# First query block of a fused decoder layer: ScalarE rounds half 0 ahead of an input copy, and two filler products are dropped

## The chip, the cores and the metric

The kernel runs on 8 cores of one Trainium2 chip, one sequence of the batch on each core, with the same program and no traffic between the cores. The metric is the device time in microseconds of the slowest core, the median of several runs.

## What is computed

The reference is one decoder layer on x of 8 x 512 x 256 with post-layernorm: linear attention, cross attention over a context of the same shape, and a gated feed-forward part. The part around the change is the seam between the first layernorm and the cross attention:

```python
x = layernorm(x + linear_attention(x, ...))          # x1 in the kernel
q = split_heads(x @ Wq.T + bq)                       # 16 heads of 16
k = split_heads(ctx @ Wk.T + bk)
v = split_heads(ctx @ Wv.T + bv)
scores = einsum('bhqd,bhkd->bhqk', q, k) / sqrt(16)
attn = softmax(scores, axis=-1)
out = einsum('bhqk,bhkd->bhqd', attn, v) @ Wo.T + bo
x = layernorm(x + out)
x = layernorm(x + ffn(x, ...))
```

## The kernel before

Each core holds its 512 tokens as 4 tiles of 128 tokens and works through the layer once, in stages that lie one behind the other. Every engine has a program written by hand, in a fixed order, and semaphores join them; there is no scheduler.

**The seam.** The first layernorm gives x1 in four token tiles. ScalarE scales tiles 0 and 1, VectorE tiles 2 and 3. TensorE transposes x1 (`to_halves`, L1104) in two halves of 256 tokens into three PSUM banks: half 0 goes to bank 6, the two feature chunks of half 1 go to banks 7 and 5. Copies bring them to SBUF as `x1T`, which is another name for the tile `xT`: ScalarE copies half 0 and feature chunk 0 of half 1 (L596 is the line of its copy helper), VectorE copies chunk 1 of half 1 (L823). `project_Q(h)` (L1132, four products) then makes the queries of feature chunk 0, for half h, in bank h.

**The split of the queries.** Scores are made in bf16 from operands that were split in three bf16 parts. ScalarE rounds the query block to its high part with the bias (`Q_high`, L640), VectorE takes the rest (L867), rounds that to the middle part (L870) and subtracts for the low part (L872); the semaphores `qhi_ready`, `qmid_ready` and `qlo_ready` count halves. For the first four heads TensorE selects the rows of a head out of the parts by products with 0/1 matrices `pick` (`pick_halves(h, part)`, L1155, two products for each part), which replaces a DMA; ScalarE copies the selection to `QS` (`pick_copy`). All other heads are stacked by DMAs that SyncE issues: `stack_K` (L387) and `stack_Q` (L395), each of 24 and 18 transfers.

**The maxima.** For every head and token tile a score tile of 128 x 512 is made (`max_scores`, L1191), and VectorE takes its negated row maximum (L830), 64 times in the kernel. The first 12 run ahead of everything else. After the first eight, VectorE splits the maxima (L843 to L852), TensorE turns them into rows, and the pairs of the attention begin: scores (L1220), exponential on ScalarE (L679), products with the values (L1232), with further maxima between them, about 44 to 96 us. The layernorm, the gate and the feed-forward part follow.

**The filler products.** `keep_warm(bank, n)` (L1059) issues n products of a zero tile, 128 x 512 in bf16, whose result nobody reads. The change touches the call `keep_warm(3, 2)` at L1275. It stands on TensorE's queue between `project_Q(1)` and the first `pick_halves`.

GpSimd, after its part of the first layernorm, adds a bias to x1 once `qlo_ready` is 2 (L462), waits for the first split of the maxima, and then splits the second feature chunk of the queries (L508 to L512). Later it splits the feed-forward weights as they arrive (L557, L559).

Of the kernel before, what the change touches and what calls it, by code (L numbers as in the profile page):

```python
# [69 lines left out]
def decoder_layer(nc, d):  # L70
# [28 lines left out]
    with ExitStack() as ctx:  # L99
# [3 lines left out]
        def sem(name):  # L103
            return ctx.enter_context(nc.semaphore(name))

        ps = ctx.enter_context(nc.psum_tensor("ps", [P, 8, 512], F32))
# [46 lines left out]
        with ExitStack() as early:  # L153
# [12 lines left out]
            x1T = xT  # L166
# [91 lines left out]
        x1T_done, x1T_act, x1T_dve, x1b_ready = sem("x1T_done"), sem("x1T_act"), sem("x1T_dve"), sem("x1b_ready")  # L258
# [39 lines left out]
        HALF_BANK = (6, 7, 5)  # L298
# [3 lines left out]
        def tokens(h):  # L302
            return slice(h * T // 2, (h + 1) * T // 2)
# [279 lines left out]
        def _(act):  # L583
# [11 lines left out]
            def copy(dst, src):  # L595
                return nc.scalar.activation(dst, src, ACT.Copy)  # L596
# [35 lines left out]
            K_high(1)  # L632
            act.wait_ge(x1T_done, 1)
            copy(x1T[:, :, tokens(0)], ps[:, HALF_BANK[0], :].rearrange("p (c t) -> p c t", c=C)).then_inc(x1T_act, 1)
            act.wait_ge(x1T_done, 2)
            copy(x1T[:, 0, tokens(1)], ps[:, HALF_BANK[1], tokens(0)]).then_inc(x1T_act, 1)

            def Q_high(c, bank, ts, count):
                act.wait_ge(Q_done, count)
                nc.scalar.activation(q_part[0][:, c, ts], ps[:, bank, 0:ts.stop - ts.start], ACT.Identity,  # L640
                                     bias=b_q2[:, c:c + 1]).then_inc(qhi_ready, 1)

            def pick_copy(m):
                act.wait_ge(picked, m + 1)
                if m < 2:
                    copy(QS[0:ROWS, slot(0, 0):slot(0, 1) + 1:C, tokens(m)],
                         ps[0:ROWS, PICK_BANK[m], :].rearrange("p (j t) -> p j t", j=2)).then_inc(pick_ready, 1)
                else:
                    copy(QS[0:ROWS, slot(0, m), :], ps[0:ROWS, PICK_BANK[m], :]).then_inc(pick_ready, 1)
# [5 lines left out]
                                ps[ROWS_AT[a]:ROWS_AT[a] + NSPLIT, RING_BANK["rows", k], 0:T // 2].bitcast(BF16))  # L655
                last.then_inc(rows_ready, 1)

            for h in range(2):
                Q_high(0, h, tokens(h), h + 1)
            pick_copy(0)  # L660
            pick_copy(1)
            Q_high(1, OB, slice(0, T), 3)
# [371 lines left out]
        def _(pe):  # L1034
# [21 lines left out]
            def keep_warm(bank, n):  # L1056

                for _ in range(n):
                    nc.tensor.matmul(ps[:, bank, :], warm[:, 0:P], warm[:, :], start=True, stop=True)  # L1059
# [212 lines left out]
                    last = nc.tensor.transpose(ps[:, LAST_BANK[h], chunk(t)], att2[:, t, chunk(1)], ident[:, :])  # L1272
                last.then_inc(last_aT, 1)

            keep_warm(3, 2)  # L1275
            pe.wait_ge(setup_pool, SETUP_K)
            pe.wait_ge(kr_ready, C)
            for part, ready in enumerate((qhi_ready, qmid_ready, qlo_ready)):
# [230 lines left out]
```

## Time and profile before

| what | value |
|---|---|
| median of 3 runs | 144.08 us (144.0 to 144.29) |
| the profiled execution, its own time | 143.97 us |
| its span on the slowest core (core 4, shown below) | 141.8 us |
| spans of the 8 cores | 140.5 to 141.8 us |
| busy share of the span: TensorE, VectorE, ScalarE, GpSimd | 90%, 70%, 51%, 45% |
| share of the chain that ended last: TensorE, VectorE, ScalarE | 70%, 18%, 5% |

The trace shows one execution. A row of a timeline gives the start, the time covered by the group, the engine, the line, the operation, the tile written and the tiles read, and how many instructions the row merges; in brackets stands how long the engine sat idle before it and what released it. "PE" is TensorE's product, "PEld" its weight load, "DVE" VectorE, "ACT" ScalarE, "POOL" GpSimd, "SPq" the queue from which SyncE issues DMAs. The difference between the profiled execution's own time and its span, 143.97 - 141.8 = 2.2 us, lies outside the first and the last instruction.

### The profile page before, as it was taken

The numbers are of one execution on the slowest core, as the hardware profiler recorded it, in microseconds if no ns is written. First come the engines' busy times: TensorE is split into PE (matmuls) and PEld (weight loads), VectorE is DVE, ScalarE is ACT, GpSimd is POOL, SyncE is SP. The second block draws the span as 40 slices with busy tenths as digits, with TensorE's granted clock in tenths as the row PEclk, the third lists the DMA queues.
The fourth block names the chain that finished last, engine by engine and source line by source line (L and its number), as shares of the span: only waits on it lengthen the run. The fifth ranks groups of instructions, "written<-read, shape, count | busy, mean of one in ns | idle before, by whom it ended". The sixth has DMA issues, their size and how long they took to land.

```text
span 141.8 us, 2171 instructions; the slowest of 8 cores (140.5 to 141.8 us)
## 1 busy us (share of the span) xinstructions
PE 128.2 (90%) x748; PEld 68.9 (49%) x748; DVE 99.2 (70%) x229; ACT 73.0 (51%) x110; POOL 64.3 (45%) x103
## 2 busy tenths in 40 slices
PE   6999999988899999999999999999979989999900
PEld 2234676755436433322332223326549954799900
DVE  2004576976898998989898974582843939999782
ACT  3017604163267789797779776844073026663030
POOL 6899491544709624256570600000245001999230
PEclk9999999999999999999999999999999999999996
DMA  4549940232232321992000000000000000000003
GB/s 123 156 145 227 299 136 0 74 106 82 96 111 99 107 103 27 295 306 34 0 5 0 0 0 0 5 0 0 0 0 5 2 0 0 0 5 0 0 0 148
DMA packets 8968, 9.55 MB, mean 67 GB/s; under 512 B 2237, under 2 KB 7613, under 8 KB 8958
## 3 DMA queue, kind: packets, MB, share of 16 engines
q1 hardware_dynamic: 8526, 9.09, 21.4%
q10 hardware_dynamic: 432, 0.33, 1.0%
q8 instruction: 6, 0.10, 0.3%
q14 instruction: 4, 0.03, 0.1%
HBM read 5.94 MB, written 0.52 MB: 46 GB/s over the span
## 4 chain that ended last, share of the span: by engine, by line
PE 70%; DVE 18%; ACT 5%; issue 3%; POOL 2%; POOLq 1%; DVEq 0%
PE ps L1232 10%; PE ps L1191 8%; PE ps L1363 8%; PE ps L1220 8%; DVE nm L830 7%; PE ps L1385 7%; PE ps L1059 5%; PE ps L1038 3%; PE ps L1044 2%; PE ps L1075 2%; DVE stats L742 2%; PE ps L1126 2%; PE ps L1256 2%; PE ps L1132 2%; PE ps L1375 2%
## 5 line engine op out<-in xcount | busy, mean ns | idle before, releaser
L830 DVE TENSOR_REDUCE nm<-ps 128x1 f32<-128x512 f32 x64 | 40.7, 685 | 5.1 <-PE ps L1191 5.1
L679 ACT ACTIVATE prob<-ps 128x1024 f32<-128x1024 f32 x32 | 32.1, 1022 | 8.8 <-PE ps L1220 8.3
L1191 PE MATMUL ps<-KS,QS 96*128 96x512 bf16 x64 | 21.9, 381 | 1.9 <-ACT QS L596 1.0
L1220 PE MATMUL ps<-QS,KS 99*128 99x512 bf16 x64 | 18.8, 380 | 0.0
L574 POOL TENSOR_TENSOR hid_part<-prob,hid_part 128x512 fp32r<-128x512 f32 x7 | 11.9, 1737 | 11.5 <-ACT hid_part L596 11.5
L1232 PE MATMUL ps<-prob,V 128*32 128x512 f32 x128 | 16.8, 604 | 0.0
L1191 PEld LDWEIGHTS ps<-KS,QS 96*128 96x128 bf16 x64 | 6.1, 96 | 18.3 <-DVE nm L830 12.0
L468 POOL TENSOR_TENSOR rstd<-vareps,half 128x2 f32<-128x2 f32 x4 | 2.8, 695 | 26.0 <-DVE vareps L748 25.9
L1385 PE MATMUL ps<-w_out_part,hid_part 128*128 128x256 f32 x96 | 12.5, 289 | 0.0
L1363 PE MATMUL ps<-x2T_part,w_i_part 128*128 128x256 f32 (+1 forms) x72 | 12.5, 327 | 0.0
L1385 PEld LDWEIGHTS ps<-w_out_part,hid_part 128*128 128x128 f32 x96 | 12.0, 189 | 0.3
L596 ACT ACTIVATE QS<-ps 3x512 bf16<-3x512 bf16 (+1 forms) x18 | 10.6, 587 | 2.7 <-PE ps L1155 1.8
L1059 PE MATMUL ps<-warm 128*128 128x512 bf16 x32 | 10.1, 450 | 1.2 <-DVE warm L735 1.2
L1363 PEld LDWEIGHTS ps<-x2T_part,w_i_part 128*128 128x128 f32 x72 | 10.2, 190 | 1.2 <-issue 0.2
L764 DVE SCALAR_TENSOR_TENSOR qT<-qexp,qT 128x512 f32<-128x512 f32 x2 | 1.4, 685 | 10.6 <-ACT qexp L601 10.6
L1220 PEld LDWEIGHTS ps<-QS,KS 99*128 99x128 bf16 x64 | 5.6, 98 | 6.2 <-issue 2.6
L1010 DVE TENSOR_TENSOR prob<-prob,O 128x512 f32<-128x512 f32 x8 | 7.8, 972 | 0.3
L526 POOL CAST nm_part<-nm 128x8 bf16<-128x8 f32 x6 | 1.1, 191 | 14.3 <-DVE nm L830 14.3
L596 ACT ACTIVATE hid_part<-prob 128x512 fp32r<-128x512 f32 x7 | 4.4, 633 | 4.9 <-PE ps L1385 3.1
L458 POOL MEMSET KS<- 3x8192 bf16 x1 | 6.9, 6919 | 0.1
L596 ACT ACTIVATE attT<-ps 128x512 f32<-128x512 f32 (+1 forms) x6 | 2.9, 490 | 7.3 <-PE ps L1104 5.5
L1059 PEld LDWEIGHTS ps<-warm 128*128 128x128 bf16 x32 | 3.4, 111 | 6.4 <-issue 3.2
(192 smaller groups left out, 212.0 us busy)
## 6 DMA issues: line engine op xcount, KB each, us to landing
KS<-k_part SPq DMA_DIRECT2D x24, 64.0 KB, 2.6
QS<-q_part SPq DMA_DIRECT2D x18, 64.0 KB, 2.6
w_i<-in_ffn_WiT SPq DMA_DIRECT2D x1, 1024.0 KB, 6.8
w_out<-in_ffn_WoT SPq DMA_DIRECT2D x1, 1024.0 KB, 10.3
xT<-in_xT SPq DMA_DIRECT2D x2, 256.0 KB, 4.4
ctxT<-in_ctxT SPq DMA_DIRECT2D x1, 512.0 KB, 4.9
x<-in_x SPq DMA_DIRECT2D x1, 512.0 KB, 8.3
out<-x SPq DMA_DIRECT2D x2, 256.0 KB, 2.1
```

The costliest lines, as they stand in the source:

```text
L458: step(nc.gpsimd.memset(KS[ROWS:MROWS, :, :], 1.0))
L574: nc.gpsimd.tensor_tensor(hid_part[1][:, f % HID, :], hid[:, f, :], hid_part[0][:, f % HID, :].bitcast(F32), ALU.subtract).then_inc(hid_lo, 1)
L596: return nc.scalar.activation(dst, src, ACT.Copy)
L679: nc.scalar.activation(prob[:, u % PROBS, 2 * i:2 * i + 2, :], ps[:, SC[p % 2]:SC[p % 2] + 2, :], ACT.Exp, scale=SCALE).then_inc(exp_done, 1)
L830: nc.vector.reduce_max(nm[:, g % 2, t, j:j + 1], ps[:, RING_BANK["max", n], :], AX_X, negate=True)\
L1010: nc.vector.tensor_tensor(hid[:, f, :], hid[:, f, :], t2[:, f % 2, :], ALU.add).then_inc(h_ready, 1)
L1059: nc.tensor.matmul(ps[:, bank, :], warm[:, 0:P], warm[:, :], start=True, stop=True)
L1191: nc.tensor.matmul(ps[:, bank, :], QS[0:ROWS, slot(g, j), chunk(t)], KS[0:ROWS, slot(g, j), :], start=True, stop=True).then_inc(mx_done, 1)
L1220: last = nc.tensor.matmul(ps[:, SC[p % 2] + a, :], KS[0:MROWS, head, chunk(kt)], QS[0:MROWS, head, :], start=True, stop=True)
L1232: last = nc.tensor.matmul(ps[32 * j:32 * j + 32, VALUE_BANK[g], :], V[:, kt, GH * g + j, :], prob[:, u % PROBS, j, :], start=(kt == 0), st ...
L1363: nc.tensor.matmul(ps[:, f % Z, ts], w_i_part[w][:, c * F + f * P:c * F + (f + 1) * P], x2T_part[a][:, c, ts], start=(n == 0 and c == 0 an ...
L1385: last = nc.tensor.matmul(ps[:, Z + j // 2, (j % 2) * D:(j % 2 + 1) * D], hid_part[a][:, f % HID, chunk(j)], w_out_part[w][:, f * D:(f + 1 ...
```

## The change

Two edits. On ScalarE the high part of half 0 (`Q_high(0, 0, ...)`) stands ahead of the copy of feature chunk 0 of half 1, where it stood behind it. On TensorE the call `keep_warm(3, 2)` is gone. Nothing else differs.

```diff
             copy(x1T[:, :, tokens(0)], ps[:, HALF_BANK[0], :].rearrange("p (c t) -> p c t", c=C)).then_inc(x1T_act, 1)
-            act.wait_ge(x1T_done, 2)
-            copy(x1T[:, 0, tokens(1)], ps[:, HALF_BANK[1], tokens(0)]).then_inc(x1T_act, 1)
-
             def Q_high(c, bank, ts, count):
                 act.wait_ge(Q_done, count)
...
-            for h in range(2):
-                Q_high(0, h, tokens(h), h + 1)
+            Q_high(0, 0, tokens(0), 1)
+            act.wait_ge(x1T_done, 2)
+            copy(x1T[:, 0, tokens(1)], ps[:, HALF_BANK[1], tokens(0)]).then_inc(x1T_act, 1)
+            Q_high(0, 1, tokens(1), 2)
             pick_copy(0)
             pick_copy(1)
...
-            keep_warm(3, 2)
             pe.wait_ge(setup_pool, SETUP_K)
             pe.wait_ge(kr_ready, C)
```

ScalarE before, from the rounding of the second key block to the selections' copies (`xT` is x1T, `q_part` the high part):

```order
L618 ACTIVATE k_part<-ps,cols 128x512 [waits K_done]
L596 ACTIVATE xT<-ps 128x2x256 [waits x1T_done]
L596 ACTIVATE xT<-ps 128x256 [waits x1T_done]
L640 ACTIVATE q_part<-ps,cols 128x256 [waits Q_done] x2
L596 ACTIVATE QS<-ps 96x2x256 [waits picked] x2
```

ScalarE in the changed kernel, the same place (L637 is what L640 was):

```order
L618 ACTIVATE k_part<-ps,cols 128x512 [waits K_done]
L596 ACTIVATE xT<-ps 128x2x256 [waits x1T_done]
L637 ACTIVATE q_part<-ps,cols 128x256 [waits Q_done]
L596 ACTIVATE xT<-ps 128x256 [waits x1T_done]
L637 ACTIVATE q_part<-ps,cols 128x256 [waits Q_done]
L596 ACTIVATE QS<-ps 96x2x256 [waits picked] x2
```

The first of the two roundings moved past one copy; the second keeps its place.

TensorE before, from the second query projection to the first score tile:

```order
L1132 MATMUL ps<-xT,w_q 128x256 [waits x1T_dve,x1T_act]
L1132 MATMUL ps<-xT,w_q 128x256
L1059 MATMUL ps<-warm 128x512 x2
L1155 MATMUL ps<-q_part,pick 96x256 [waits qhi_ready,kr_ready,setup_pool]
L1155 MATMUL ps<-q_part,pick 96x256
L1155 MATMUL ps<-q_part,pick 96x256 [waits qmid_ready]
L1155 MATMUL ps<-q_part,pick 96x256
L1155 MATMUL ps<-q_part,pick 96x256 [waits qlo_ready]
L1155 MATMUL ps<-q_part,pick 96x256
L1155 MATMUL ps<-q_part,pick 96x256 [waits qhi_ready]
L1155 MATMUL ps<-q_part,pick 96x256
L1191 MATMUL ps<-KS,QS 128x512 [waits pick_ready,KS_in0]
```

TensorE in the changed kernel, the head of the same place:

```order
L1131 MATMUL ps<-xT,w_q 128x256 [waits x1T_dve,x1T_act]
L1131 MATMUL ps<-xT,w_q 128x256
L1154 MATMUL ps<-q_part,pick 96x256 [waits qhi_ready,kr_ready,setup_pool]
L1154 MATMUL ps<-q_part,pick 96x256
L1154 MATMUL ps<-q_part,pick 96x256 [waits qmid_ready]
```

The selections follow the projection directly, and everything behind them stands one row earlier.

## Rows read from the trace of the kernel before

**Rows 1.** The page's first line: span of the slowest core.

```profile
span 141.8 us, 2171 instructions; the slowest of 8 cores (140.5 to 141.8 us)
```

**Rows 2.** The chain that ended last, 34 to 42 us: start, us, what.

```profile
34.18 0.43 PE ps L1059 x2
34.61 0.67 PE ps L1155 x6
...
35.31 0.60 ACT QS L596
...
36.46 4.89 DVE nm L830 x8
```

**Rows 3.** Timeline of TensorE around the seam.

```profile
30.90 1.13 PE L1132 MATMUL ps<-xT,w_q 128*128 128x256 f32 x4 [0.69 <-ACT xT L596]
...
33.08 1.10 PE L1132 MATMUL ps<-xT,w_q 128*128 128x256 f32 x4 [0.61 <-DVE xT L823]
34.02 0.59 PE L1059 MATMUL ps<-warm 128*128 128x512 bf16 x2
34.45 1.04 PE L1155 MATMUL ps<-q_part,pick 128*96 128x256 bf16 x8
36.04 0.38 PE L1191 MATMUL ps<-KS,QS 96*128 96x512 bf16 x1 [0.56 <-ACT QS L596]
```

**Rows 4.** Timeline of ScalarE around the seam.

```profile
32.51 0.38 ACT L596 ACTIVATE xT<-ps 128x256 f32<-128x256 f32 x1 [1.66 <-PE ps L1104]
32.79 0.47 ACT L640 ACTIVATE q_part<-ps,cols 128x256 bf16<-128x256 f32 x1
34.22 0.47 ACT L640 ACTIVATE q_part<-ps,cols 128x256 bf16<-128x256 f32 x1 [0.96 <-PE ps L1132]
```

**Rows 5.** Timeline of VectorE around the seam.

```profile
32.51 0.42 DVE L823 COPY xT<-ps 128x256 f32<-128x256 f32 x1 [0.85 <-PE ps L1104]
33.29 0.48 DVE L867 SCALAR_TENSOR_TENSOR qexp<-ps,cols,q_part 128x256 f32<-128x256 f32 x1 [0.36 <-ACT q_part L640]
33.81 0.29 DVE L870 CAST q_part<-qexp 128x256 bf16<-128x256 f32 x1
34.13 0.42 DVE L872 TENSOR_TENSOR q_part<-qexp,q_part 128x256 bf16<-128x256 f32 x1
...
35.57 0.42 DVE L872 TENSOR_TENSOR q_part<-qexp,q_part 128x256 bf16<-128x256 f32 x1
```

**Rows 6.** SyncE's DMA issues: timeline, and a page line (KB each, us to landing).

```profile
24.70 12.38 SPq L387 DMA_DIRECT2D KS<-k_part  x18
37.13 3.78 SPq L395 DMA_DIRECT2D QS<-q_part  x6
...
QS<-q_part SPq DMA_DIRECT2D x18, 64.0 KB, 2.6
```

**Rows 7.** Timeline of GpSimd: the bias on x1, and where weights arrive.

```profile
36.17 2.77 POOL L462 TENSOR_TENSOR x1b<-x,rows 128x256 f32<-128x256 f32 x4 [2.53 <-DVE q_part L872]
...
47.70 0.19 POOL L526 CAST nm_part<-nm 128x8 bf16<-128x8 f32 x1 [1.04 <-DVE nm L830]
...
61.06 0.61 POOL L557 CAST w_i_part<-w_i 128x512 fp32r<-128x512 f32 x1 [1.54 <-DMA w_i<-in_ffn_WiT]
...
64.60 0.19 POOL L526 CAST nm_part<-nm 128x8 bf16<-128x8 f32 x1 [1.58 <-DVE nm L830]
```

**Rows 8.** Windows: busy us of PE, PEld, DVE, ACT, POOL; granted clock, DMA share, GB/s.

```profile
30.00:36.00 6.00, 4.19 (x24) 2.95 (x22) 4.27 (x10) 2.66 (x6) 2.55 (x5) 1.00 0.29 93
36.00:42.00 6.00, 5.76 (x24) 2.71 (x24) 5.41 (x12) 2.81 (x5) 2.77 (x4) 1.00 0.30 103
...
140.00:142.00 2.00, 0.00 (x0) 0.00 (x0) 0.00 (x0) 0.00 (x0) 0.00 (x0) 0.50 0.34 131
```

**Rows 9.** Timeline of TensorE on core 4: its first products.

```profile
1.25 4.02 PE L1059 MATMUL ps<-warm 128*128 128x512 bf16 x9 [1.25 <-DVE warm L735]
...
6.81 1.47 PE L1059 MATMUL ps<-warm 128*128 128x512 bf16 x6
```

## The prediction

> **What bounds the kernel now.** I read the chain of waits first, since the change touches one seam of some 4 us and all that counts is what ends last there. Between 34 and 41 us the chain [rows 2] runs without a gap through the two filler products (34.18, 0.43 us), six selection products (34.61, 0.67), ScalarE's copy of the selection (35.31, 0.60), the first score tile (36.04 in [rows 3]) and then eight row maxima on VectorE back to back (36.46, 4.89). So the filler products are on the path, not beside it: they sit at the head of the queue while the selections behind them wait their turn. The reader should see in the timelines of the three engines [rows 3 to 5] which other condition would stop the selections if the filler were not there.
>
> The selections need, in this order, the high, the middle and the low part of half 0. The high part was rounded by ScalarE at 32.79 [rows 4], directly behind its copy of 32.51. But its input was complete long before: the first query projection began at 30.90 and ended 1.13 us later, at 32.03 [rows 3]. ScalarE's copy was queued ahead of the rounding and waited for the transposes until 32.51. VectorE took the rest at 33.29, the middle part at 33.81 and the low part at 34.13, done at 34.55 [rows 5]. Selections of 128x256 are issued every 0.11 us (six from 34.45, while the last needs 0.27 to end; 0.67 in all on the chain), so the low part's pair is due at 34.45 + 4 x 0.11 = 34.89, later than 34.55 by 0.34. That slack is smaller than the filler's 0.43: with the filler gone and ScalarE's order kept, the low part would end the wait instead, and the whole 0.43 would not come.
>
> **The change part by part.**
>
> *Filler removed.* Two products, 0.43 us by the chain, issued 34.02 to 34.45 [rows 2, 3]. Without them the selections can be issued from 34.02 if their parts are there; the low part's pair would be due at 34.02 + 0.44 = 34.46.
>
> *High part moved on ScalarE.* Nothing is added; one instruction of 0.47 us goes ahead of one of 0.38 us. It can start when the projection has ended, 32.03, plus the 0.04 us that lie between the end of the second projection (33.08 + 1.10 = 34.18) and its rounding (34.22): 32.07, not 32.79. How long does it keep the engine? The copy and the rounding behind it started 0.28 us apart although the copy lasts 0.38, so about 0.1 us of an instruction overlaps with the next; the rounding then blocks the engine for some 0.37 us, to 32.44. The copy starts at 32.51 as before. Bound from the other side: with no overlap at all it ends at 32.54, and the copy starts 0.03 us late and ends at 32.92; VectorE's copy of the other chunk ends at 32.51 + 0.42 = 32.93 and is what releases the second projection [rows 3, 5]. Cost of the move: 0 as forecast, 0.03 at most if the end times of the products are modelled right. Nobody else waits behind that copy on ScalarE until 34.22.
>
> *VectorE.* It is in order, and its own copy ends at 32.93, so the rest of half 0 starts there and not at once: 32.93 instead of 33.29, 0.36 us earlier. The two steps behind keep their distances of 0.52 and 0.32: the low part starts at 33.77 and is done at 34.19. The selections' need of 34.46 is met with 0.27 us to spare. The same check for the others: high part done 32.54, middle part 33.45 + 0.29 = 33.74, both before 34.02.
>
> *The path after that.* The last selection of half 0 ends at 34.61 + 0.67 - 0.43 = 34.85. ScalarE is free: its second rounding began at 34.22 and lasts 0.47, to 34.69. The copy of the selection starts at 34.88, 0.43 earlier. The first score tile follows at 36.04 - 0.43 = 35.61. Between them stand two selections of half 1 that need the high part of half 1, at 34.69; they fit before 35.61. VectorE's first maximum is then due at 36.46 - 0.43 = 36.03. VectorE is busy with the low part of half 1 until 35.57 + 0.42 = 35.99 [rows 5]; this half is not earlier at all, because the second projection is not. It is just free, with 0.04 us left. That is what is late next: a larger gain at this place would have been cut off by it. TensorE's selections of the middle and low parts of half 1 stand behind the first and the second tile, now from 35.83 and about 36.26, and the low part is there at 35.99.
>
> *Is the 0.43 kept to the end?* From there the eight maxima are a solid block of VectorE work, and behind them the chain is TensorE and VectorE to the end, each released by the other. What could hold it is work at a fixed time. SyncE issues its first 18 transfers without a pause from 24.70 to 37.08 and then six of the queries from 37.13 [rows 6]: they don't move, being bound by issuing and not by the query parts. They are issued by 40.91, and with 2.6 us from issue to landing [rows 6] they are there at 43.5. The 17th tile, which needs them, comes when sixteen maxima are done, about 47.7 [rows 7]; 4 us to spare, 0.4 less than before. GpSimd's bias on x1 waits for the low part of half 1 and stays at 36.17, ending 38.94, well ahead of the first split of the maxima past 41 us. The weights arrive at 61.06 from a DMA that does not move; their first splitting ends near 63, ahead of the split of maxima that comes at 64.60 and now at 64.17 [rows 7]. I find no fixed event with less than 0.43 us of slack, so I keep the whole.
>
> Sum: -0.43 (filler) + 0 (move; 0 to +0.03) + 0 (downstream; 0 to +0.43 if something fixed absorbs it) = -0.43 us. Against the profiled execution, span 141.8 [rows 1] and own time 143.97, that gives 141.4 and 143.54. That execution lies 0.11 under the median, so for the median I expect 144.08 - 0.43 = **143.65 us**, a change of -0.30%. A measurement of this kernel can tell about 0.2%, or 0.29 us, from no change, so the gain is a little above what can be seen.
>
> **The clock.** The granted clock is 1.00 (2.4 GHz) in 30 to 36 us, where TensorE is busy for 4.19 of 6 us, and again in 36 to 42; it is 0.50 (1.2 GHz) only at the very end, in 140 to 142, with the engine idle since its last product [rows 8]. After the change the idle gaps of 0.69, 0.61 and 0.56 us in that stretch are the same [rows 3]; there is only 0.43 us less work between them. So I take no clock cost. In the Trainium skill, "TensorE: Matmul & The Clock Gate", the section on psum-queue depth-cycling speaks against this: there, frequent short idling between groups of products was enough for the clock to swing between half and full. This trace does not bear it out so far, with three such gaps in 6 us at 1.00; by it the clock could fall here, which is rival C.
>
> **The rivals.**
>
> A. *The gain is partly lost at the seam.* If the rounding holds ScalarE longer, or the waits on three semaphores at the first selection, until now hidden behind the filler, cost TensorE time once they stand open, the path starts 0.05 to 0.3 us later. For it: the margins are thin, 0.04 us on VectorE and on ScalarE. Against: none of the margins is negative, and a satisfied wait leaves no mark on the queue of rows 3. Were the reordering to have no effect, the low part would be ready at 34.55 and the last pair end near 34.99, a gain of about 0.3 instead of 0.43. This gives 143.75 to 144.0; I take 143.85.
>
> B. *The gain is swallowed later.* Another core or a fixed transfer sets the end, and the time stays at 144.08. For it: the metric is the slowest of eight cores, whose spans differ by 1.3 us [rows 1] from their start alone. Against: nothing in the sum above depends on when a core started, so all should gain.
>
> C. *Slower: the clock falls.* With less work between three gaps, TensorE drops to 1.2 GHz somewhere in 34 to 40 us. Price: the first nine filler products, of 128x512, took 4.02 us, six later ones 1.47 [rows 9]; less the 0.38 of a single one's length, that is 3.64 / 8 = 0.46 us from start to start against 1.09 / 5 = 0.22. Work at the lower level takes twice its time. In 36 to 42 us the engine is busy for 5.76 of 6 us [rows 8], so hardly any cover is there. I price it as a fall over about 4 us, as long as those first nine took: it loses up to 2.0 us of work, less about 0.4 that was waiting on VectorE; at the low end, a fall of 1 us loses 0.5, which about cancels the gain. Net of the gain: 144.08 - 0.43 + 1.6 = 145.25. It decides from a fall of some 1.5 us upward, on any one core. Against it: the clock of 1.00 over the same three gaps [rows 3, 8].
>
> That the change does not do what it says is excluded by the order of the instructions on both engines.
>
> **How the numbers follow.** Forecast 0.68; A 0.15; B 0.10; C 0.07. The forecast lies 0.14 us beyond the bound of 0.29; with runs that scatter by 0.1 to 0.2 us (144.0 to 144.29) about 0.57 of its 0.68 shows as faster. A puts 0.04 there and the rest within, B all but 0.02 within, C lies on the slow side, as do 0.01 of the others. Faster 0.62, same 0.29, slower 0.09. The range reaches from the forecast less the scatter, 143.35, to B with its scatter, 144.2, and leaves out C and the tails.
>
> **What the new profile would show.** ScalarE's first rounding near 32.1 and its copy still at 32.5; the second projection at 33.08 with VectorE's copy as releaser; selections from 34.02, the first score tile at 35.6, the first maximum at 36.0, the eighth's end at 40.9; every later row 0.4 earlier, the clock at 1.00 until TensorE is done. Times are relative to the start of the half: loads at the start may shift a core as a whole, so the distance from the first projection (30.90) to the first maximum is the test: 5.56 us before, 5.13 after. It is wrong if the second projection moves, if the first selections wait for the low part, if a gap opens ahead of tile 4 or tile 16, or if a window past 34 us shows 0.50.

## The result, and the profile after

| | before | changed |
|---|---|---|
| median of 15 runs | 144.10 us (143.41 to 144.29) | 143.68 us (143.26 to 144.04) |
| ratio to before | | 0.9972, 95% interval 0.996 to 0.9984 |
| span of the slowest core | 141.8 us | 141.6 us |
| spans of the 8 cores | 140.5 to 141.8 us | 139.9 to 141.6 us |

The kernel got 0.28% faster, 0.40 us by the ratio, and the interval (0.23 to 0.58 us) excludes zero. 143.65 had been forecast. That the two medians lie within 0.03 us is luck, since the runs tell the gain to no better than about 0.17 us either way. The span alone would tell little, as cores start at different times; the profiled core is now core 1. So all comparisons below go by distances within a core, from the start of the first query projection.

The chain that ended last in the changed kernel, over the same stretch as [rows 2]; start, us, what:

```profile
33.26 1.12 PE ps L1131 x4
...
34.40 0.49 ACT q_part L637
...
34.91 0.50 DVE qexp L866
...
35.43 0.31 DVE q_part L869
...
35.76 0.42 DVE q_part L871
...
36.20 4.88 DVE nm L829 x8
```

The filler and the six selections are gone from it. As the page draws it, it now runs through the split of half 1 on ScalarE and VectorE to the first maximum; TensorE's path ends only 0.01 us before that, and an experiment below shows that TensorE's path is the one that decides. TensorE's timeline in the changed kernel answers to [rows 3]:

```profile
31.08 1.13 PE L1131 MATMUL ps<-xT,w_q 128*128 128x256 f32 x4 [0.69 <-ACT xT L596]
...
33.26 1.10 PE L1131 MATMUL ps<-xT,w_q 128*128 128x256 f32 x4 [0.61 <-DVE xT L822]
34.20 1.15 PE L1154 MATMUL ps<-q_part,pick 128*96 128x256 bf16 x8
35.79 0.38 PE L1190 MATMUL ps<-KS,QS 96*128 96x512 bf16 x1 [0.44 <-ACT QS L596]
```

ScalarE's, to [rows 4], and VectorE's, to [rows 5]:

```profile
32.25 0.48 ACT L637 ACTIVATE q_part<-ps,cols 128x256 bf16<-128x256 f32 x1 [1.22 <-PE ps L1131]
32.69 0.39 ACT L596 ACTIVATE xT<-ps 128x256 f32<-128x256 f32 x1
34.40 0.48 ACT L637 ACTIVATE q_part<-ps,cols 128x256 bf16<-128x256 f32 x1 [1.33 <-PE ps L1131]
35.05 0.59 ACT L596 ACTIVATE QS<-ps 96x512 bf16<-96x512 f32 x1 [0.18 <-PE ps L1154]
...
32.69 0.42 DVE L822 COPY xT<-ps 128x256 f32<-128x256 f32 x1 [0.86 <-PE ps L1103]
33.03 0.47 DVE L866 SCALAR_TENSOR_TENSOR qexp<-ps,cols,q_part 128x256 f32<-128x256 f32 x1
33.54 0.42 DVE L869 CAST q_part<-qexp 128x256 bf16<-128x256 f32 x1
34.00 0.43 DVE L871 TENSOR_TENSOR q_part<-qexp,q_part 128x256 bf16<-128x256 f32 x1
```

From the first projection: second projection 33.26 - 31.08 = 2.18 us (33.08 - 30.90 = 2.18 before); the high part 1.17 (1.89); ScalarE's copy 1.61 (1.61); the first score tile 4.71 (5.14); the first maximum 36.20 - 31.08 = 5.12 (5.56). On the eight cores this last distance is 5.11 or 5.12, before 5.55 or 5.56: 0.43 to 0.45 us less on every one. From there to the first split of the maxima it is 4.91 us in both kernels, and from that split to the last layernorm 93.1 us in both. So the whole gain is made at the seam, and all of it reaches the end. The granted clock at the seam, as in [rows 8]:

```profile
30.00:36.00 6.00, 4.26 (x24) 3.01 (x24) 4.13 (x10) 2.92 (x6) 2.73 (x5) 1.00 0.34 103
36.00:42.00 6.00, 5.80 (x24) 2.55 (x22) 5.84 (x14) 2.92 (x5) 2.80 (x5) 1.00 0.35 107
```

It is 1.00 in both windows on all eight cores.

### The profile page after: what moved, and what is told of

The parts are those of the page before. It is cut to its first block, busy times and chain, and to the rows that moved or that the text cites. A ratio compares the mean times of both kernels' runs of the same rounds, so it can differ in the third digit from the quotient of the medians.

```text
span 141.6 us, 2167 instructions; the slowest of 8 cores (139.9 to 141.6 us)
## 1 busy us (share of the span) xinstructions
PE 128.2 (91%) x746; PEld 68.6 (48%) x746; DVE 99.1 (70%) x229; ACT 73.3 (52%) x110; POOL 64.1 (45%) x103
## 4 chain that ended last, share of the span: by engine, by line
PE 70%; DVE 18%; ACT 5%; issue 3%; POOL 2%; POOLq 1%; DVEq 0%
PE ps L1231 10%; PE ps L1361 8%; PE ps L1190 8%; PE ps L1219 8%; DVE nm L829 7%; PE ps L1383 7%; PE ps L1058 4%; PE ps L1043 3%; PE ps L1037 3%; PE ps L1074 2%; DVE stats L741 2%; PE ps L1125 2%; PE ps L1255 2%; PE ps L1131 2%; PE ps L1373 2%
## 5 line engine op out<-in xcount | busy, mean ns | idle before, releaser
L1361 PE MATMUL ps<-x2T_part,w_i_part 128*128 128x256 f32 (+1 forms) x72 | 12.5, 327 | 0.0
L1361 PEld LDWEIGHTS ps<-x2T_part,w_i_part 128*128 128x128 f32 x72 | 10.2, 190 | 1.2 <-issue 0.2
L1058 PE MATMUL ps<-warm 128*128 128x512 bf16 x30 | 9.5, 455 | 1.2 <-DVE warm L734 1.2
```

Source lines behind the costliest of these rows:

```text
L1361: nc.tensor.matmul(ps[:, f % Z, ts], w_i_part[w][:, c * F + f * P:c * F + (f + 1) * P], x2T_part[a][:, c, ts], start=(n == 0 and c == 0 an ...
```

## The experiments

"Seam" means the distance from the first query projection to the first maximum, in the profile of each kernel; it varies by 0.01 to 0.02 us between cores. Of the parts behind the seam, all kernels but two have the same 4.91 us from the first maximum to the split of the maxima (within 0.01) and 93.1 to 93.2 us from there to the last layernorm; the two are named. "Tile 0" is the first score tile, and its distance too is counted from the first query projection. Ratios are to the kernel before, run on the same chip as the kernel in question; four kernels without a ratio ran once, and are judged by their profile alone. Diffs are against the changed kernel unless said. No kernel leaves out a part of the result: filler products compute nothing that is read.

### Each edit alone, and the filler doubled

The filler removed alone, from the kernel before:

```diff
-            keep_warm(3, 2)
             pe.wait_ge(setup_pool, SETUP_K)
```

> The filler products removed, ScalarE's order as before. Measure: from the start of the first query projection to the first row maximum, 5.56 us before and 5.12 in the changed kernel. My theory (the low part of half 0 ends the wait once the filler is gone): the low part is done 3.65 us after the projection's start, its pair of selections was due at 3.56, so the pair waits and the first maximum comes at about 5.3 (gain 0.25 of the 0.44). Rival (the reordering is worth nothing, the filler is all): 5.12.

Seam 5.32 us, ratio 0.9992 (0.9971 to 1.0013). The chain of this kernel on core 1, in which the first projection started at 31.21:

```profile
33.39 1.10 PE ps L1132 x4
34.49 0.87 PE ps L1155 x6
...
35.38 0.60 ACT QS L596
```

Six selections cover 0.87 us and not 0.67: 0.20 us of waiting is in them. The low part, begun at 34.45, was done at 34.87, 3.66 after the projection's start. That is 0.10 late, and yet the seam lost 0.20: the first product of the pair began at 34.93, 0.06 after the end of the low part's row, and the second product came 0.14 behind it, not 0.11. The first maximum comes 0.24 us earlier than before and 0.20 later than in the changed kernel. In time the ratio can't tell it from before, and neither from a gain of 0.24 us; the seam can.

The reordering alone, with the filler put back:

```diff
             pe.wait_ge(x1T_dve, 1)
             project_Q(1)
...
+            keep_warm(3, 2)
             pe.wait_ge(setup_pool, SETUP_K)
```

> The high part of half 0 ahead of the copy, the filler products kept. Theory (the filler heads TensorE's queue and ends last whatever the parts do): 5.56 us from the first query projection to the first maximum, time as before within 0.1 us. Rival (the earlier split helps by itself): 5.3 or less.

Seam 5.55 to 5.56, ratio 1.001 (0.999 to 1.0031). An earlier high part is worth nothing by itself, as long as two products stand in front of its user. With [rows 2] this fixes how the 0.44 us divide: 0.24 from the filler in any case, and 0.20 that the filler's removal gives only if the low part comes sooner.

Twice the filler, in the changed kernel:

```diff
+            keep_warm(3, 4)
             pe.wait_ge(setup_pool, SETUP_K)
```

> The changed kernel with four filler products where before had two. Theory (filler is on the path one for one, 0.22 us each): first maximum 5.12 + 0.86 = 5.98 us after the first query projection, whole kernel 0.42 us slower than before. Rival (a part of it is hidden behind the split on VectorE): 5.8 or less.

Seam 5.98 to 5.99, ratio 1.0026 (1.0012 to 1.004), 0.37 us slower than before against 0.42 expected. The filler is on the path one for one, 0.22 us for a product, and the runs resolve a change of this size.

### Why VectorE's cast became longer

The cast of the middle part took 0.29 us before [rows 5] and 0.42 in the changed kernel. GpSimd's subtraction for the keys covered 32.66 to 33.82 in that profile, and the cast, now earlier, fell beside it:

```profile
32.66 1.16 POOL L499 TENSOR_TENSOR k_part<-kf,k_part 128x512 bf16<-128x512 f32 x1
```

The experiment holds GpSimd back:

```diff
             pool.wait_ge(kmid_ready, C)
+            pool.wait_ge(qlo_ready, 1)
             nc.gpsimd.tensor_tensor(k_part[2][:, 1, :], ...)
```

> The changed kernel, GpSimd's subtraction for the low key part of the second block held until the low query part of half 0 is done. Theory (VectorE's cast of the middle part, 0.29 us before and 0.42 in the changed kernel, is slowed by GpSimd working beside it): the cast takes 0.29 again, and the first maximum stays at 5.12 since there was room. Rival (the cast is slowed by something else, or its length matters): 0.42 again, or the maximum comes sooner.

GpSimd's and VectorE's timelines on core 5, where the projection starts at 30.98:

```profile
34.34 1.15 POOL L500 TENSOR_TENSOR k_part<-kf,k_part 128x512 bf16<-128x512 f32 x1 [1.86 <-DVE q_part L872]
...
33.44 0.29 DVE L870 CAST q_part<-qexp 128x256 bf16<-128x256 f32 x1
33.77 0.43 DVE L872 TENSOR_TENSOR q_part<-qexp,q_part 128x256 bf16<-128x256 f32 x1
...
35.33 0.32 DVE L870 CAST q_part<-qexp 128x256 bf16<-128x256 f32 x1
```

The cast is back at 0.29 and the low part done 3.22 us after the projection's start, not 3.35. The seam stays at 5.12. The held-back subtraction (34.34 to 35.49) now lies beside the cast of half 1, begun at 35.33, and that one takes 0.32.

The Trainium skill, "SBUF — State Buffer", section "Who interferes with whom", holds that a VectorE cast in a two-port mode and a GpSimd instruction take an exclusive lock on a shared pair of ports, and that the later one blocks for the whole of the other. The trace agrees, though no row says in which mode this cast runs. The two stretched casts had different lengths of GpSimd's work still before them, 0.28 us in the changed kernel (33.82 - 33.54) and 0.16 here (35.49 - 35.33), and both ended at the same distance behind GpSimd's row: 33.96 - 33.82 = 0.14 and 35.65 - 35.49 = 0.16. On all eight cores of these two kernels the distance is 0.14 to 0.16. The cast's length is not 0.28 + 0.29 = 0.57, though. If the cast was blocked until GpSimd was done, the first half or so of its usual 0.29 passed while it waited; no row shows that part by itself.

### What is late next

In the changed kernel the chain passes through VectorE's low part of half 1, which ended at 36.18, with the first maximum at 36.20. But the first score tile ended at 35.79 + 0.38 = 36.17, so it was open which of the two held the maximum. Three experiments shorten one path or both.

TensorE's path, by issuing the high part's selections in the gap ahead of the second projection:

```diff
+            pe.wait_ge(setup_pool, SETUP_K)
+            pe.wait_ge(qhi_ready, 1)
+            pick_halves(0, 0)
             pe.wait_ge(x1T_act, 2)
             pe.wait_ge(x1T_dve, 1)
             project_Q(1)
...
-            for part, ready in enumerate((qhi_ready, qmid_ready, qlo_ready)):
+            for part, ready in ((1, qmid_ready), (2, qlo_ready)):
```

> The changed kernel, the two selections of the high part of half 0 issued ahead of the second query projection, in TensorE's idle time. TensorE's path gets up to 0.22 us shorter, 0.1 if the low part then ends the wait. Theory (VectorE's split of half 1 ends at 5.10 us after the first projection and is now the bound): tile 0 earlier, near 4.6 in place of 4.71, first maximum still at 5.12. Rival (TensorE alone sets it): first maximum at 4.9 to 5.0.

Tile 0 at 4.59 to 4.61 as expected, but the first maximum at 5.01 to 5.02: my theory fell. The two rows that show why, of VectorE on core 2:

```profile
35.95 0.43 DVE L871 TENSOR_TENSOR q_part<-qexp,q_part 128x256 bf16<-128x256 f32 x1
36.31 1.29 DVE L829 TENSOR_REDUCE nm<-ps 128x1 f32<-128x512 f32 x2
```

The maximum began 0.36 us after the subtraction before it, which lasts 0.43: it did not wait for the end. In the changed kernel the distance is 36.20 - 35.76 = 0.44, so VectorE had at least 0.08 us to spare and TensorE's path was still the one that decided. (Two selections, 0.22 us, had left TensorE's path, but tile 0 came only 0.10 earlier: the low part of half 0, done at 3.36, was now 0.03 us late for its pair, due at 3.33.)

VectorE's path, by giving the low part of half 1 to GpSimd:

```diff
+            pool.wait_ge(qmid_ready, 2)
+            pool.wait_ge(qlo_ready, 1)
+            nc.gpsimd.tensor_tensor(q_part[2][:, 0, tokens(1)], qf[:, 0, tokens(1)], q_part[1][:, 0, tokens(1)],
+                                    ALU.subtract).then_inc(qlo_ready, 1)
```

(and the same subtraction left out on VectorE for half 1)

> The changed kernel, the low part of half 1 made by GpSimd, not VectorE. VectorE is free 0.43 us earlier, at 4.67 after the first projection. Theory (the two paths tie): first maximum at 5.10 to 5.12, only 0.02 gained, but VectorE is seen idle ahead of it. Rival (VectorE alone sets it): 4.7 to 4.8.

Seam 5.12, with VectorE idle for 0.48 us ahead of the maximum until TensorE released it, here on core 3:

```profile
36.19 4.87 DVE L833 TENSOR_REDUCE nm<-ps 128x1 f32<-128x512 f32 x8 [0.48 <-PE ps L1195]
```

That agrees: VectorE did not decide.

Early selections once more, with GpSimd's key subtraction held back as well, so that the low part of half 0 does not stop its pair:

> Early selections and GpSimd's subtraction held back, both at once. The low part of half 0 is then done 0.14 us sooner and no longer stops its pair. Theory (VectorE is the bound once TensorE's path is short enough, and can begin a maximum 0.36 us after the low part of half 1 began): tile 0 at 4.50 us, first maximum still at 5.02. Rival (TensorE's path alone sets it, as the early selections by themselves suggested): first maximum at 4.91.

Tile 0 at 4.49, first maximum at 5.03 to 5.05. VectorE's timeline on core 3, where the projection started at 31.31 and tile 0 at 35.80:

```profile
36.01 0.43 DVE L872 TENSOR_TENSOR q_part<-qexp,q_part 128x256 bf16<-128x256 f32 x1
36.35 1.88 DVE L830 TENSOR_REDUCE nm<-ps 128x1 f32<-128x512 f32 x3
```

Tile 0 ended at 36.18, and the maximum began at 36.35, 0.34 after the subtraction: here VectorE holds it. So a cap by VectorE exists, at 5.03 to 5.05 in this kernel, and not at the 5.12 that the changed kernel reaches. GpSimd, moved later, lies beside the cast of half 1 once more (0.32 us in place of 0.29). Without that the low part of half 1 begins at 4.67, and 4.67 + 0.34 gives a cap of 5.01, by estimate.

Early selections and the low part of half 1 on GpSimd together:

> The changed kernel with both: early selections of the high part and the low part of half 1 on GpSimd. Theory (a tie of two paths, each just shortened): first maximum 4.9 to 5.0 us after the first projection, 0.1 to 0.2 us less than in the changed kernel, 143.5 us in all, 0.4% under before. Rival (some third wait, the low part of half 1 from the slower GpSimd above all, stops tile 2 or tile 4): no gain over the changed kernel, a gap in the eight maxima.

Seam 5.01 to 5.02, as with the early selections alone, though VectorE now stands idle ahead of the first maximum. So TensorE's path alone suffices for 5.01 to 5.02. On core 0:

```profile
36.15 4.97 DVE L833 TENSOR_REDUCE nm<-ps 128x1 f32<-128x512 f32 x8 [0.38 <-PE ps L1198]
```

But the maxima to their split take 5.00 to 5.02 us and not 4.91, on all cores. GpSimd's subtraction takes 0.67 us, the selections of the low part come at 36.57 on core 0, ScalarE's copy behind them at 37.02, and the eight maxima lose 0.1 us. Ratio 0.9972 (0.9961 to 0.9984), that of the changed kernel. Here the expected range for the seam held, and the rival's gap came too.

The early selections alone were the best by the seam, so they were timed:

> The kernel with the early selections again, now timed. One profile gave 5.02 us from the first query projection to the first maximum, 0.10 less than the changed kernel, with all later distances the same. Theory (the whole seam gain reaches the end): 0.54 us under before, ratio 0.9963, against 0.9972 for the changed kernel; the difference of 0.1 us between the two is below what the runs can tell. Rival (the end does not follow the seam): ratio 0.998 or more.

Seam 5.01 to 5.02, all that follows as before; ratio 0.9965 (0.995 to 0.998). By the profile it is 0.10 us ahead of the changed kernel. The two ratios, 0.9965 and 0.9972, agree with that and can't prove it.

### What the clock would cost

The twelve filler products after the attention removed from the changed kernel, to see what a fall of the clock costs and looks like:

```diff
-            keep_warm(0, 10)
             columns(0)
-            keep_warm(0, 2)
             columns(1)
```

> The changed kernel without the twelve filler products after the attention, while the second layernorm runs; TensorE then idles some 3.2 us ahead of the first transpose and again 0.5 us ahead of the second. It measures the cost of the clock. Theory (a gap of this length is another thing than gaps of 0.6 us): the granted clock falls to 0.50 near there and the feed-forward part gets 1 to 3 us longer. Rival (filler is not needed there either): clock 1.00 throughout, time as in the changed kernel.

Ratio 1.0088 (1.0069 to 1.0106) from four executions, against 0.9972 with them: 1.2%, or 1.7 us, slower. This is the second kernel with a different length behind the seam: 94.6 to 95.2 us in place of 93.1. TensorE's timeline and the windows, on the slowest core, core 3:

```profile
98.05 2.41 PE L1255 MATMUL ps<-w_o,attT 128*128 128x256 f32 x10
103.62 2.26 PE L1398 MATMUL ps<-ident,x 128*128 128x128 f32 x8 [3.17 <-ACT x L697]
```

```profile
102.00:104.00 2.00, 0.38 (x2) 0.41 (x3) 1.19 (x7) 1.09 (x2) 0.90 (x3) 0.65 0.00 0
104.00:106.00 2.00, 1.95 (x10) 1.55 (x9) 0.71 (x2) 1.17 (x3) 0.45 (x2) 0.50 0.00 0
106.00:108.00 2.00, 2.00 (x20) 1.77 (x23) 0.00 (x0) 1.00 (x2) 2.00 (x2) 0.50 0.00 0
108.00:110.00 2.00, 2.00 (x21) 1.62 (x14) 0.18 (x2) 0.28 (x1) 0.42 (x1) 0.64 0.00 0
```

After 3.17 us without work the clock is at its lower level, 1.2 GHz (0.50), until some time past 108 us. On the other seven cores the fall comes later: 1.00 in 102 to 104, 0.58 to 0.87 in 104 to 106, 0.50 to 0.57 in 106 to 108, 0.77 or more after it; they lose 1.5 us each, core 3 loses 2.1. On core 3 the first transpose comes 62.8 us after the split of the maxima (62.7 on core 3 of the changed kernel), so the loss lies behind it, where the clock is low. In the changed kernel, with filler, the same windows show 1.00. So filler is worth 1.5 us and more in one place of this kernel, and two products of it cost 0.43 in another.

## Why the prediction was right, step by step

**Filler on the path, 0.43 us.** Right: 0.22 us for each product by the kernel with four, and 0.44 for two once nothing else stops the selections.

**The high part moved, at no cost.** Right. It began 1.17 us after the projection (forecast 32.07 - 30.90 = 1.17), and the copy behind it kept its 1.61. The copy started 0.44 us behind the rounding, but together with VectorE's copy, which waits for the same transposes; so 0.44 only bounds how long the rounding held ScalarE, and the 0.37 of the forecast is neither shown nor refuted.

**The low part in time.** The conclusion held, the number did not: 3.35 us after the projection instead of 3.29. The step took the cast at 0.29 us from [rows 5]; moved earlier it fell beside GpSimd and took 0.42, while the start of the chain on VectorE came 0.08 sooner than I had it: the rest began 33.03 - 32.69 = 0.34 us after the copy, which lasts 0.42. The two errors partly cancelled, which was luck. The need was at 3.56, so 0.21 us were left of the forecast 0.27.

**The low part would end the wait without the reordering.** Right: seam 5.32 with the filler gone alone. I had put that case at a gain of about 0.3 us; it was 0.24, since the wait cost more than the 0.10 us by which the low part was late.

**VectorE just free, with 0.04 us left, and next to bind.** Here a step missed. The first maximum was due when it came, 5.12 against 5.13, but I counted VectorE busy until its subtraction's end. It begins the next instruction 0.34 us after that one started where nothing else holds it, so the margin was 0.44 - 0.34 = 0.10, and a larger gain was not cut off at 5.12: the early selections reached 5.01 to 5.02. The forecast had let 0.1 us of an instruction overlap with the next on ScalarE and none on VectorE.

**All of it kept to the end.** Right on all eight cores, by the equal distances behind the seam. No fixed event took anything.

**The clock.** Right: 1.00 throughout at the seam. Of the three gaps, said to stay the same, the last became 0.44 us instead of 0.56, as the last two selections waited for the high part of half 1 (34.40 + 0.48 = 34.88), without harm. The price in rival C, up to 2.0 us, was of the right size: where the clock did fall, in another stretch, it cost 1.5 to 2.1 us by the profile. Its ground was weaker than it looked, as the profile gives a granted clock of 1.00 for the stretch of the slow first nine filler products [rows 9] too. The run without the later filler gives a factor of about 1.8 for its own stretch: on core 3 eight products of L1361 were issued in 1.99 us at 0.50 (105.53 to 107.52), and in 1.13 us at 1.00 in the changed kernel (103.99 to 105.12). By the Trainium skill's section on psum-queue depth-cycling ("TensorE: Matmul & The Clock Gate") frequent short idling can make the clock swing; with gaps of 0.69, 0.61 and 0.44 us in about 5 us this stretch shows no such swing.

Rival A lost by the profile, rival B by the equal distances and by an interval that excludes 1, rival C by the clock of 1.00 on all eight cores.

## What to carry to other kernels

A filler product at the head of an in-order queue is free only while the instruction behind it waits for something else. Read what that is: if the slack is smaller than the filler, removing it pays in full only with a second edit that brings the next input forward, and that edit alone shows nothing. Filler that covers a gap of 3 us on TensorE is another matter and was worth 1.5 us and more here. The rows' ends are a poor guide to what waits for what: VectorE was free 0.1 us before its row ended, and TensorE lost 0.20 us to a part that came 0.10 late. For changes of a few tenths of a microsecond, compare distances within a core in the profile; they repeat to 0.02 us where the runs scatter by several tenths.

## What was not expected of the hardware

- A VectorE cast of 128x256 took 0.32 to 0.45 us beside a GpSimd subtraction that reads two SBUF tiles, and 0.29 without it; holding GpSimd's instruction back restored it for half 0. An instruction that moves in time can change its length by its new neighbours. The stretched cast ended 0.14 to 0.16 us behind the end of GpSimd's row, however much of that row was left when it began.
- A row maximum began 0.34 us after the start of an independent VectorE subtraction of 128x256 that lasts 0.43 by the profile. The end that a row shows is not when the engine is free for the next.
